# Attention block and gated recurrence: first maxima within the projections, second parts on ScalarE, other loads and sums

### What does this kernel compute?

```python
# x (8, 512, 256), ctx (8, 1601, 128), 16 heads of 16, all float32
def attention(x, ctx):                       # x is layer-normalised
    q, k, v = heads(x@Wq+bq), heads(x@Wk+bk), heads(x@Wv+bv)
    y = softmax(where(causal, q@k.T/4, -inf)) @ v
    qc, kc, vc = heads(x@Wcq+bcq), heads(ctx@Wck+bck), heads(ctx@Wcv+bcv)
    y = y + softmax(qc@kc.T/4) @ vc
    return merge(y) @ Wp + bp

def recurrence(x):                           # x is layer-normalised, 8 steps of 512 rows
    for xt in x:
        f, i = sigmoid(xt@wf.T+c@uf.T+bf), sigmoid(xt@wi.T+c@ui.T+bi)
        g = tanh(xt@wc.T + c@uc.T + bc)
        c = f*c + i*g
    return tanh(x@wo.T + c@uo.T + bo)        # c is the last one

x = x + attention(layernorm(x), ctx)
out = x + recurrence(layernorm(x))
```

### Which lines change?

Of the first step's 65 units (64 maxima and a transpose), 36 run within the projections of batches 4 to 7, nine a batch after places 2 to 10, in the two banks that also hold the transposes of x. The loads of that step's operands move from batch 6 to batches 2 and 3. ScalarE makes the second parts in place of VectorE. At the start, only x and ctx of batch 0 and the context weights load at first; the other weights wait for x, and two context units come ahead of the first transpose. In the recurrence the transposes for the next step stand between the fifth and the sixth gate. In the closing pass VectorE reads PSUM directly and there is a buffer for each batch; the residual has been stored in the output already, three batches are added onto it by DMA, and four are read back.

```diff
+        EARLY_PLACES, EARLY_BATCHES = range(2, 11), range(B // 2, B)
+        EARLY_UNITS, PRE_UNITS = FIRST_MAX[:EARLY], [SMAX_T] + FIRST_MAX[EARLY:]
+        XT_AFTER = 5
+        BY_DMA = 3
-        PROJECT_TILE, XT_TILE = 2, 8
+        PROJECT_TILE, XT_TILE = 4, 10
...
 # SyncE
+            sp.wait_ge(ctx_loaded[0], 16)
             load_x(1, 1)
             load_ctx(1, 1)
...
+            for b in range(B):
+                half = b % 2
...
+                store_a(b, half, load_next_slot if b in (2, 3) else lambda: None)
...
+                if b == 3:
+                    load_v(0, 0)
             wait_phase_a(sp)
             load_qk(1, 1)
             max_rows(0, 0, unit_of(-1, 0, SMAX_T))
...
 # ScalarE
+            act.wait_ge(x_loaded[0], 16)
             act.dma_start(wproj[:, :, :, :], w_proj).then_inc(w_loaded, 16)
...
+                act.wait_ge(unit_evacuated, b * UNITS + place + 1 + UNIT_RING)
+                nc.scalar.activation(st[:, 1, :], rest[(half * UNITS + place) % CUT_RING][:, 0:w],
+                                     ACT.Copy).then_inc(part2_made, 1)
...
 # TensorE
+            def early_unit(n):
+                if n == 0:
+                    pe.wait_ge(qk_loaded[0], 4 * SLOTS * 16)
+                if n >= 2:
+                    pe.wait_ge(early_used[n % 2], n // 2)
+                first_maximum(EARLY_UNITS[n], ps[:, n % 2, :], (q_sb[0], k_sb[0], cq_sb[0], kc_sb[0])).then_inc(early_ready, 1)
...
                     if place == TRANSPOSE_AT and not last:
+                        if b in EARLY_BATCHES:
+                            done = early_unit_at(b, EARLY_PLACES[-1]) + 1
+                            for n in range(2):
+                                pe.wait_ge(early_used[n], (done + 1 - n) // 2)
                         x_transposed(b + 1, 1 - half)
...
-                gates_c(t)
-                x_transposes(t + 1, n2 + 2)
+                gates_c(t, lambda: x_transposes(t + 1, n2 + 2))
...
 # GpSimd, closing pass
+            for q in range(BY_DMA):
+                pool.wait_ge(x2_stored, 16 * (q + 1))
+                pool.wait_ge(h_ready, q + 1)
+                nc.gpsimd.dma_start(out[q].rearrange("(t p) c -> p t c", p=P), fin[q][:, :, :],
+                                    accum_op=ALU.add).then_inc(out_added, 16)
...
 # VectorE, closing pass
+            for q in range(B):
+                nc.vector.tensor_tensor(out=fin[q][:, :, :], in0=hx_all[:, q, :, :],
+                                        in1=ps[:, 6:8, :].rearrange("p k (q c) -> p (k q) c", c=C),
+                                        op=ALU.add).then_inc(z_ready, 1)
+            dve.wait_ge(x2_returned, 16 * (B - 1 - BY_DMA))
+            for q in range(BY_DMA, B):
...
+                nc.vector.tensor_tensor(out=fin[q][:, :, :], in0=x2_q[:, :, :], in1=fin[q][:, :, :],
+                                        op=ALU.add).then_inc(o_ready, 1)
```

More of the change, by code:

```diff
@@ L155, in block_kernel @@
             hx_all = sb(sd, "hx_all", [P, B, NQ, C])
[L156 to L159, removed]
+            fin = [sb(sd, f"fin{i}", [P, NQ, C]) for i in range(B)]
+            x2_back = [sb(sd, f"x2_back{i}", [P, NQ, C]) for i in range(4)]
         ACC_BANK, MISC_BANK, MISC_BANKS = 4, 5, 3
@@ L166, in block_kernel @@
         w_loaded = sem("w_loaded")
+        rows_loaded = sem("rows_loaded")
+        wp_loaded = sem("wp_loaded")
         wffn_loaded = sem("wffn_loaded")
@@ L202, in block_kernel @@
         o_turned = sem("o_turned")
+        early_ready = sem("early_ready")
+        early_used = [sem(f"early_used{i}") for i in range(2)]
         misc_ready = sem("misc_ready")
@@ L222, in block_kernel @@
         normc_ready = sem("normc_ready")
-        x2_kept = sem("x2_kept")
+        x2_stored = sem("x2_stored")
         xh_ready = sem("xh_ready")
@@ L231, in block_kernel @@
         h_ready = sem("h_ready")
-        o_ready = [sem(f"o_ready{i}") for i in range(2)]
-        out_stored = [sem(f"out_stored{i}") for i in range(NF)]
+        out_stored = sem("out_stored")
+        out_added = sem("out_added")
+        x2_returned = sem("x2_returned")
+        o_ready = sem("o_ready")
         UNIT_RING = 4
@@ L250, in block_kernel @@
         STATS_AT, JOIN_AT, FACTORS_AT, XHAT_AT, TRANSPOSE_AT = 3, 4, 5, 8, 11
-        WCTX_DMAS, W_DMAS = 3, 2
+        WCTX_DMAS = 2
         GATES = 3 * NC
@@ L285, in block_kernel, with early_unit_at @@
         SMAX_T, CMAX_T = ("smax_t",), ("cmax_t",)
-        PRE_UNITS = SELF_MAX + CROSS_MAX[:6] + [SMAX_T] + CROSS_MAX[6:]
-        STEP_ORDER = PRE_UNITS[:3] + [CMAX_T] + PRE_UNITS[3:]
+        STEP_BASE = SELF_MAX + CROSS_MAX[:6] + [SMAX_T] + CROSS_MAX[6:]
+        STEP_ORDER = STEP_BASE[:3] + [CMAX_T] + STEP_BASE[3:]
+        EARLY_PLACES, EARLY_BATCHES = range(2, 11), range(B // 2, B)
+        EARLY = len(EARLY_PLACES) * len(EARLY_BATCHES)
+        FIRST_MAX = SELF_MAX + CROSS_MAX
+        EARLY_UNITS, PRE_UNITS = FIRST_MAX[:EARLY], [SMAX_T] + FIRST_MAX[EARLY:]
+        assert EARLY > len(SELF_MAX)
+        def early_unit_at(b, place):
+            if b not in EARLY_BATCHES or place not in EARLY_PLACES:
+                return None
+            return EARLY_BATCHES.index(b) * len(EARLY_PLACES) + EARLY_PLACES.index(place)
         STEP_UNITS = len(STEP_ORDER)
@@ L413, in store_a @@
                              v_st[half][:, :, :, :, :].rearrange("p g t h d -> p g (t h d)")).then_inc(v_stored[half], 16)
-            for stored in kc_stored + self_stored + v_stored + out_stored:
+            for stored in kc_stored + self_stored + v_stored:
                 sp.sem_inc(stored, 16)
@@ L483, in batch_b @@
                         move_y(b, g)
-            for stored in kc_stored + self_stored:
-                sp.wait_ge(stored, 32)
             slots = iter(range(SLOTS))
@@ L494, in load_next_slot @@
                     break
[L496 to L499, removed]
+            for b in range(B):
+                half = b % 2
+                if b == 2:
+                    for stored in kc_stored + self_stored:
+                        sp.wait_ge(stored, 32)
+                    sp.wait_ge(v_stored[0], 32)
+                if b + 2 < B:
+                    sp.wait_ge(t_ready, b * NC + NC)
+                    load_x(b + 2, half)
+                store_a(b, half, load_next_slot if b in (2, 3) else lambda: None)
+                if b + 2 < B:
+                    load_ctx(b + 2, half)
+                if b == 3:
+                    load_v(0, 0)
             wait_phase_a(sp)
@@ L510, in _, with store_x2 @@
             wait_phase_b(sp)
+            def store_x2(t):
+                sp.wait_ge(statc_done, t + 1)
+                sp.dma_start(out[t].rearrange("(t p) c -> p t c", p=P), x2[:, :, :]).then_inc(x2_stored, 16)
             with sp.Fori(1, B) as t:
@@ L514, in _ @@
                 sp.dma_start(xc[:, :, :], x[t].rearrange("(t p) c -> p t c", p=P)).then_inc(xc_loaded, 16)
[L515 to L522, removed]
+                store_x2(t - 1)
+            store_x2(B - 1)
+            sp.wait_ge(x2_stored, 16 * B)
+            for q in range(BY_DMA, B - 1):
+                sp.dma_start(x2_back[q - BY_DMA][:, :, :],
+                             out[q].rearrange("(t p) c -> p t c", p=P)).then_inc(x2_returned, 16)
+            for q in range(BY_DMA, B):
+                sp.wait_ge(o_ready, q - BY_DMA + 1)
+                sp.dma_start(out[q].rearrange("(t p) c -> p t c", p=P), fin[q][:, :, :]).then_inc(out_stored, 16)
+            sp.wait_ge(out_stored, 16 * (B - BY_DMA))
+            sp.wait_ge(out_added, 16 * BY_DMA)
         @block.gpsimd
@@ L590, in _ @@
             factors(0)
+            pool.wait_ge(norm_ready, 1)
+            for n, k in enumerate((kc_sb[0], k_sb[0])):
+                nc.gpsimd.memset(k[ROWS:ROWS_M, :, :], 1.0).then_inc(ones_set[0], 1)
+                pool.wait_ge(ones_set[0], n + 1)
             with pool.Fori(0, B // 2 - 1) as i:
@@ L629, in add_bias @@
             def add_bias(t):
+                pool.wait_ge(rows_loaded, 16)
                 pool.wait_ge(xc_loaded, t * 16 + 16)
                 if not isinstance(t, int):
-                    pool.wait_ge(statc_done, t)
+                    pool.wait_ge(xh_ready, t)
                 nc.gpsimd.tensor_tensor(out=xb[:, :, :], in0=xc[:, :, :],
@@ L667, in _ @@
             wait_phase_b(pool)
-            keep_x2(0)
             with pool.Fori(1, B) as t:
@@ L685, in _ @@
             act.dma_start(cols[:, :], b_cols).then_inc(wctx_loaded, 16)
-            act.dma_start(rows[:, :, :], b_rows.partition_broadcast(P)).then_inc(wctx_loaded, 16)
+            act.wait_ge(x_loaded[0], 16)
             act.dma_start(wproj[:, :, :, :], w_proj).then_inc(w_loaded, 16)
-            act.dma_start(wp[:, :, :], w_p).then_inc(w_loaded, 16)
+            act.dma_start(rows[:, :, :], b_rows.partition_broadcast(P)).then_inc(rows_loaded, 16)
+            act.dma_start(wp[:, :, :], w_p).then_inc(wp_loaded, 16)
             def normalise_x(b, half):
```

(174 more changed lines are left out.)

12 lines of the change are left out of this document (removed).

### Where does the old version spend its time?

How to read it: one execution, slowest core, us unless ns; L and a number is a source line. 1 busy time by engine, 2 the same in 40 slices (tenths; PEclk the granted TensorE clock), 3 DMA queues, 4 the chain that set the end, 5 groups by cost and what they waited for, 6 DMA issues and landing times.

```text
span 2040.3 us, 38820 instructions
## 1 busy us (share of the span) xinstructions
PE 1945.1 (95%) x10784; PEld 730.4 (36%) x10784; DVE 1639.7 (80%) x3638; ACT 1252.0 (61%) x2542; POOL 348.1 (17%) x449
## 2 busy tenths in 40 slices
PE   6999899999999999999999999999999999999993
PEld 4666323333332333233323323332333333355552
DVE  6888889999898999799978979997999998244335
ACT  3444157777776777677767767776777777521122
POOL 4666520011100010000001101100000001111012
PEclk9999789999999999899989989998999999999996
DMA  4999842222222222222222222222222210010002
GB/s 169 333 334 339 303 116 63 63 63 73 76 76 67 74 76 63 64 63 63 64 63 63 71 63 72 77 75 63 71 77 63 63 67 15 17 31 11 19 0 83
DMA packets 115880, 184.06 MB, mean 90 GB/s; under 512 B 17248, under 2 KB 85344, under 8 KB 115424
## 3 DMA queue, kind: packets, MB, share of 16 engines
q1 hardware_dynamic: 114960, 179.55, 28.3%
q10 hardware_dynamic: 720, 2.11, 0.3%
HBM read 115.18 MB, written 61.68 MB: 87 GB/s over the span
## 4 chain that ended last, share of the span: by engine, by line
PE 90%; DVE 4%; issue 3%; ACT 2%; DMA 1%; POOL 0%; DVEq 0%; ACTq 0%; SPq 0%; POOLq 0%
PE ps L937 24%; PE ps L916 21%; PE ps L959 18%; PE ps L954 4%; PE ps L1063 4%; PE ps L1072 4%; PE ps L851 4%; PE ps L995 3%; DVE mx_c L1256 2%; PE ps L863 2%; PE ps L846 2%; PE ps L866 1%; PE ps L971 1%; ACT probs L756 1%; PE ps L964 1%
## 5 line engine op out<-in xcount | busy, mean ns | idle before, releaser
L756 ACT ACTIVATE probs<-ps 128x512 f32<-128x512 f32 (+4 forms) x2176 | 1040.7, 571 | 399.5 <-PE ps L916 399.0
L1256 DVE TENSOR_REDUCE mx_c<-ps 128x1 f32<-128x512 f32 x1536 | 957.5, 681 | 103.1 <-PE ps L959 99.8
L959 PE MATMUL ps<-kc_sb,cq_sb 96*128 96x512 bf16 x1536 | 543.2, 391 | 2.9 <-ACT neg L767 2.3
L916 PE MATMUL ps<-cq_sb,kc_sb 98*128 98x512 bf16 (+1 forms) x1664 | 541.0, 379 | 1.0 <-issue 0.6
L937 PE MATMUL ps<-probs,v_sb 128*17 128x512 f32 (+4 forms) x4352 | 539.7, 568 | 1.3 <-issue 0.2
L959 PEld LDWEIGHTS ps<-kc_sb,cq_sb 96*128 96x128 bf16 x1536 | 123.8, 97 | 464.8 <-issue 217.7
L1245 DVE CUSTOM_DVE_ANT_0 ps<-ps,mask_qk 128x128 f32<-128x128 f32 (+3 forms) x512 | 235.8, 520 | 61.4 <-PE ps L954 57.3
L613 POOL TENSOR_SCALAR_AFFINE_SELECT probs<-probs 128x512 f32<-128x512 f32 x128 | 81.6, 637 | 857.8 <-ACT probs L756 857.8
L916 PEld LDWEIGHTS ps<-cq_sb,kc_sb 98*128 98x128 bf16 (+1 forms) x1664 | 162.0, 99 | 183.5 <-ACT probs L756 48.9
L954 PE MATMUL ps<-k_sb,q_sb 96*128 96x128 bf16 (+3 forms) x512 | 135.6, 321 | 13.7 <-DVE mx_s L1245 12.0
L916 PE MATMUL ps<-q_sb,k_sb 98*128 98x256 bf16 (+3 forms) x512 | 126.1, 315 | 14.8 <-issue 14.8
(11 more groups left out here) (97 smaller groups left out, 1457.3 us busy)
## 6 DMA issues: line engine op xcount, KB each, us to landing
kc_sb<-kc_d SPq DMA_DIRECT2D x192, 200.1 KB, 3.1
kc_d<-kc_st SPq DMA_DIRECT2D x16, 1200.8 KB, 6.8
v_d<-v_st SPq DMA_DIRECT2D x8, 2312.0 KB, 11.0
v_sb<-v_d SPq DMA_DIRECT2D x32, 578.0 KB, 4.3
k_sb<-k_d SPq DMA_DIRECT2D x192, 64.0 KB, 2.7
q_sb<-q_d SPq DMA_DIRECT2D x192, 64.0 KB, 2.5
cq_sb<-cq_d SPq DMA_DIRECT2D x192, 64.0 KB, 2.3
ctx_in<-in_ctx_t SPq DMA_DIRECT2D x8, 800.5 KB, 12.9
```

The source lines that it names most:

```text
L756: nc.scalar.activation(buf[0:keys, h, lo:T], ps[0:keys, h, lo:T], ACT.Exp, scale=float(1.0 / np.sqrt(D))).then_inc(probs_ready, 1)
L916: nc.tensor.matmul(ps[0:keys, h, lo:T], lhs[g][0:ROWS_M, h, j * P:j * P + keys], rhs[g][0:ROWS_M, h, lo:T], start=True, stop=True).then_in ...
L959: mm = nc.tensor.matmul(bank[:, :], cq_sb[ng][0:ROWS, h, qt * P:(qt + 1) * P], kc_sb[ng][0:ROWS, h, c * BANK:(c + 1) * BANK], start=True, ...
L1256: nc.vector.tensor_reduce(out=mx_c[:, c, qt * G + h:qt * G + h + 1], in_=bank[:, :], op=ALU.max, axis=AX.X).then_inc(used, 1)
```

### How long did it take before?

| what | value |
|---|---|
| median of 3 runs (lowest to highest) | 2044.15 us (2041.7 to 2044.65) |
| profiled execution, its span | 2042.05 us, 2040.3 us |
| busy share: PE, VectorE, ScalarE, GpSimd | 95%, 80%, 61%, 17% |
| one batch of stage A on TensorE (its chain from 45.52 to 71.14 us) | 25.62 us |
| last projection of stage A ends | 224.64 us |
| VectorE, maximum of 128x512 (mean of all) | 681 ns |
| VectorE, second part 128x512 and 128x400, in 50 to 200 us | 606 and 360 ns |
| GpSimd, memsets for three groups after stage A | 241.23 to 263.21 us |
| one step of the recurrence (chain, 1770.39 to 1800.09 us) | 29.70 us |
| last product with c ends | 2012.40 us |

### What did the forecast say?

TensorE was taken to bound stage A, and SyncE's queue the stretch behind it; 7.7 + 6 + 2.5 - 2 - 8 - 6.3 - 9 = -9.1 us, plus 1 us for idle TensorE, gave 2036 us, range 2025 to 2046.

### Did it help?

About level: a run takes 0.38% less time than it did.

The changed kernel takes 2036.02 us (median of 7 runs, 2033.23 to 2037.07), against 2044.02 us for the kernel before beside it: ratio 0.9962, 95% interval 0.995 to 0.9974, so 8.0 us faster.

A forecast was written before the change was run, and what follows sets the result against it.

The forecast's parts named there:

- The balance and its sign: Whole kernel: terms sum to -9.1 us, plus 1 us; faster by over 0.2%: 0.72, within 0.2%: 0.14, slower: 0.14.
- the stretch between the stages: Between stage A and the cross scores: SyncE's queue stays 36 us long with or without the maxima; 2 us gained.
- The cost in stage A: Projections: 36 units 7.7 us, waits of transposes 6 us, moved operand loads 2.5 us.
- The wait of the transposes: Batches 5, 6 and 7: transposes wait for VectorE to reduce the ninth unit, about 2 us each, 6 in all.
- The units' own time: Stage A: the 36 early units take about 7.7 us of TensorE.
- The loads moved to batches 2 and 3: Batches 2 and 3: DMA engines have little room there, so the operand loads may cost another 2.5 us.
- An idle TensorE before the cross scores: Before the first cross scores: TensorE stands idle, 1 us added to the sum.
- The strongest way to the other side: Crowded VectorE makes batches 4 to 7 about 6 us longer each, loads hold back batches 2 and 3: 2050 us.
- the start: Start of the kernel: x comes alone instead of landing among all other loads, a gain of about 8 us.
- the closing pass: End of the kernel: two copies and the chain of GpSimd sums go, a gain of about 9 us.
- The recurrence: Recurrence steps: seven waits of 0.93 us for the transposed x go, a gain of 6.3 us.

### Why was the prediction right, and where its steps missed?

The forecast was 2036 us, between 2025 and 2046, and 2036.02 us was measured. The balance and its sign were right, and so was the reason given for it: early maxima cost time within the projections and are hardly paid for between the stages. Its terms were off by up to 4 us each way and partly cancelled (in the profiled executions they leave 2.6 us), so meeting the number this closely is luck.

- **The main cause of the outcome** is a gain outside the maxima, most of which the early maxima eat up. With the 36 units put back between the stages and everything else as changed the kernel takes 2015.39 us: the rest of the change is worth 27 us against the kernel before (2042.44 us beside it), and the 36 units cost some 20 of them. ScalarE's second parts, which take work off VectorE for the early units, stand in all these kernels and were not tried alone.
- **That the stretch between the stages would give little back** was the step that carried the sign, and it held. The cross scores started 35.8 us after the last store of stage A before, 35.3 us after the change, and 34.8 us with all the maxima put back. Before, VectorE's maxima and SyncE's queue ended almost together there; taking away only one of them moves nothing. The change did bring the first scores nearer to the store, from 25.9 us (267.17 - 241.23) to 18.0 (268.65 - 250.70), but TensorE then stood waiting 6.39 us for the cross maxima. The queue is 24 loads, the self maxima, 24 loads, the cross maxima, at 0.64 us an issue: with the cross maxima issued ahead of the second 24 loads the distance was 28.8 us and the kernel took 2026.2 us; with that order and all the maxima put back it was 34.7 us and 2014.4 us. The page "DMA: Bandwidth & Descriptors" of the Trainium skill says, under "Issuing engines are not separate DMA queues", that starting DMAs from several engines saves only the sequencer's time, usually small beside the DMA. For one load the trace agrees: it lands in 2.3 to 3.1 us, and its issue takes 0.64. But 24 issues in a row take 15.3 us, and they are what the scores wait for.
- **The cost in stage A was put at 16.2 us and came to 20.3.** The wait of the transposes behind the last unit of a batch was forecast at 2 us each and measured 1.95, 1.93 and 1.89. Missed was what follows it: behind two of the three waits the granted clock fell from 2.4 to 1.2 GHz, and the same four matmuls took 3.12 and 2.44 us in place of 1.72. With the matmuls between them that is about 3.4 us. With the last unit of each batch moved back between the stages the waits and the lower clock went together, three batches were 9.6 us shorter, and the kernel took 2026.44 us. The units' own time is nearer 9 us than the forecast 7.7: 0.25 us each, by those batches.
- **The loads moved to batches 2 and 3 were put at 2.5 us and cost about 1.2, as the trace reads.** The first projection of x starts 8.6 us sooner and batch 3 reaches its last projection 8.3 us sooner (114.10 against 122.38 us), so batches 0 to 3 lost 0.3 us. A store of a context projection beside these loads took 12.68 us and landed late: ScalarE waited 1.32 us for it, and the chain of waits leads from there through VectorE to 0.95 us of idle TensorE in batch 4. With the 36 units put back ScalarE waited 2.26 us for such a store and TensorE lost nothing, so it costs time only beside the early units. The loads were not put back alone.
- **An idle TensorE before the cross scores was put at 1 us; 4.1 us were lost** from the cross scores to stage C (1497.4 us in place of 1493.3). TensorE waits 14.98 us before the first scores and 6.39 before the cross scores, and starts at the lower clock (0.50 of full in 250 to 275 us, 0.81 in 275 to 300). Of the 4.1 us, 2.3 are lost by the next step, where GpSimd's first causal cut of the probabilities starts 40.9 us after the cross scores in place of 38.6. Where the rest went stays open: with eight units a batch TensorE waits 6.24 us and starts just as slowly, and the whole stretch still takes 1494.7 us.
- **The strongest way to the other side that was named** was VectorE, crowded within the projections, making batches 4 to 7 about 6 us longer each. That size came true for two of them: they took 6.95, 4.8, 6.1 and 2.1 us more. Most of it was not VectorE's load as such but the order of one unit and the transposes. It did not reach the sign, since the loads cost little and the other gains were larger.
- **The gains elsewhere**: the start was put at 8 us and gave 8.6, the closing pass at 9 and gave 9.7. The recurrence was put at 6.3 us, for seven waits of 0.93 us, which make 6.5, and gave 8.9: the transposes and the wait took 1.92 us a step (1798.17 to 1800.09 us), now the transposes take 0.87 (1809.47 to 1810.34), and the input matmuls 10.30 us in place of 10.56. These three are read from the traces, where they add up to 27.2 us; none was run alone.

### To carry to other kernels

Before work is moved out of a gap between two stages, follow every chain that ends at the gap's far side, the issue time of the DMA queue among them; where two end together, moving one buys nothing and its cost elsewhere is real. A wait of two microseconds on the engine that bounds a stage costs more than itself if its clock falls behind it (here some 1.7 us more, twice), so leave a place between the last reader of a bank and the instruction that overwrites it. Put small transfers that something waits for ahead of bulk loads in a queue.

### What did the runs show of the hardware?

- TensorE's granted clock fell from 2.4 to 1.2 GHz behind waits of 1.95 and 1.89 us in a stage where it was otherwise busy almost throughout, but not behind one of 1.93 us; four float32 matmuls of 512 columns took 3.12, 2.44 and 1.72 us there.
- The second part of a projection, 128x400, takes ScalarE 0.53 us and VectorE 0.36; at 128x512 it is 0.63 and 0.61 us. ScalarE had the room: 18.4 us busy of 30.
- VectorE's sum of 128x1024 with one operand straight from two PSUM banks took 1.21 us, and as long with both in SBUF (1.22 us); eight in a row took 9.14 us.
- Three DMAs of 512 KB that add onto the output landed in 8.4 us (median), beside other traffic. The five plain stores of the same size in the same pass landed in 6.7 us, those of the residual during the recurrence in 2.9. Issuing the three took GpSimd 4.12 us.
